# Router logits from raw rows and centred router weights, with the tokens turned between attention's last steps

### What is the reference?

```python
def _layernorm(x, axis=-1, eps=1e-05):          # no weights
    m = jnp.mean(x, axis=axis, keepdims=True)
    v = jnp.var(x, axis=axis, keepdims=True)
    return (x - m) / jnp.sqrt(v + eps)

def _L0_ffn_ref(x, Wg, W1, W2):                 # x: (T, 128), E = 8 experts
    logits = xt @ Wg                            # (T, 8)
    probs = softmax(logits)
    _, top_idx = top_k(probs.T, T // E)         # each expert takes T/8 tokens
    ...                                         # tok2exp and its weight for each token
    out = sum over e of gate[e] * (gelu(xt @ W1[e]) @ W2[e])

x = x + attention(_layernorm(x), qk, ov)
x = x + ffn(_layernorm(x), Wg, W1, W2)
x = x + mixer(x, ...)                           # with the dense feed-forward
x = x + ffn(_layernorm(x), Wg, W1, W2)
```

### What was edited?

- The router's weights are centred on chip. SP loads a copy of Wg, spread over all partitions (512 KB), behind ov; POOL adds up its 128 rows in seven halvings, scales by -1/128 and adds the result to Wg_s. Wg itself gets a semaphore of its own.
- Logits are taken from the raw rows X. In the first routed block the turns and the logits are put between attention's steps on PE and ACT: turn 0 behind step 14, turns 1 and 2 with logits 0 and 1 behind step 15, turn 3 inside step 16, the rest behind it. A turn waits for `a_fin` (the row is finished) and no longer for normed rows or factors. Banks 0 and 2 take the turned rows, bank 4 the logits.
- DVE runs steps 1 to 16 of attention without a break, then works out all 32 tiles' factors at once. `token_rows` and `later_tokens` are gone.
- In `route_ffn`, DVE multiplies the shifted logits by rs, ahead of Exp. Behind Exp, ACT writes the 32 tiles of normed rows into XN, and the store of XN waits for that.
- In the dense feed-forward `last_rows` is gone; PE's turns and logits move up by one group, and the turn waits for `d_x` (L1292's sum). `factors_of` copies the finished group's factors into rs and nmr.

```diff
+            sp.dma_start(wg_rows, Wg.rearrange("(a d) e -> a (d e)", a=1).broadcast_to([P, D * E])).then_inc(
+                s_router, 16)
...
-                ld(Wg_s[:, 0:E], Wg)
+                sp.dma_start(Wg_s[:, 0:E], Wg).then_inc(s_router, 16)
...
-                sp.wait_ge(f.turn.xs, NG)
+                sp.wait_ge(f.turn.xs, 1)
...
+            pool.wait_ge(s_router, 32)
+            half = D * E // 2
+            while half >= E:
+                ch.link(pool.tensor_tensor(wg_rows[:, 0:half], wg_rows[:, 0:half], wg_rows[:, half:2 * half], ALU.add))
+                half //= 2
+            ch.link(pool.tensor_scalar(wg_rows[:, 0:E], wg_rows[:, 0:E], -1.0 / D, None, ALU.mult))
+            pool.tensor_tensor(Wg_s[:, 0:E], Wg_s[:, 0:E], wg_rows[:, 0:E], ALU.add).then_inc(s_wide, 1)
...
@@ ScalarE @@
+            attend(FIRST + 2 * ATT_LOOP)
+            attend(B - 2)
+            tokens_turned(0)
+            attend(B - 1)
+            for g in range(1, 3):
+                tokens_turned(g)
+                kept_logits(g - 1)
+            attend(B)
+            for g in range(3, NG):
+                tokens_turned(g)
+                kept_logits(g - 1)
+            kept_logits(NG - 1)
...
                 A(pe, pe, ACT.Exp).then_inc(f.exps, 1)
+                for j in range(NT):
+                    last = A(XN[:, j, :], X[:, j, :], ACT.Identity, scale=rs[:, j:j + 1], bias=nmr[:, j:j + 1])
+                last.then_inc(f.turn.xs, 1)
...
@@ VectorE @@
-            norm_factors(slice(0, NT - GT), NT - GT)
-            token_rows(ffn[0], 0)
-            attend(B)
+            norm_factors(slice(0, NT), NT)
             dve.wait_ge(s_const, 1)
...
-                V.tensor_tensor(pe, logits, over_experts(tl), ALU.subtract).then_inc(f.shifted, 1)
+                ch.link(V.tensor_tensor(pe, logits, over_experts(tl), ALU.subtract))
+                V.tensor_tensor(pe, pe, over_experts(rs), ALU.mult).then_inc(f.shifted, 1)
...
+                if i >= BEHIND:
+                    at, tiles = slot(i, 1), slice((i - BEHIND) * GT, (i - BEHIND + 1) * GT)
+                    ch.step(V.tensor_copy(rs[:, tiles], rs2[:, at:at + GT]))
+                    ch.step(V.tensor_copy(nmr[:, tiles], nmr2[:, at:at + GT]))
...
-                last_rows(g - 1)
+            ch.wait()
             route_ffn(ffn[1], 1)
...
@@ TensorE @@
+            attend(FIRST + 2 * ATT_LOOP)
+            attend(B - 2)
+            tokens_turned(0)
+            attend(B - 1)
+            pe_.wait_ge(s_wide, 2)
+            for g in range(1, 3):
+                tokens_turned(g)
+                logits(g - 1)
+            turned_scores(B)
+            tokens_turned(3)
+            weighted(B)
+            logits(2)
+            for g in range(4, NG):
+                tokens_turned(g)
+                logits(g - 1)
+            logits(NG - 1)
...
@@ TensorE, dense feed-forward @@
-                pe_.wait_ge(ffn[1].turn.xs, g + 1)
-                pe_.wait_ge(p_xa, min(g + 5, NG))
+                pe_.wait_ge(d_x, g + 1)
+                pe_.wait_ge(p_xa, min(g + 4, NG))
...
-                if g >= BEHIND:
-                    logits(g - BEHIND)
+                if g > 1:
+                    logits(g - 2)
...
-                if g >= BEHIND - 1:
-                    tokens_turned(g - (BEHIND - 1))
+                if g > 0:
+                    tokens_turned(g - 1)
```

More of the change, by code:

```diff
@@ L417, in hybrid_kernel @@
         OUT_BANK = 4
+        TOKEN_BANK = (0, 2)
+        LOGIT_BANK = 4
         HIDDEN_BANK = (2, 6, 7, 1)
@@ L624, in _, with tokens_turned, kept_logits @@
                     attend(i * 2, FIRST + c)
-            for n in range(FIRST + 2 * ATT_LOOP, B + 1):
-                attend(n)
-            def kept_logits(f, g):
+            def tokens_turned(g):
+                act.wait_ge(ffn[0].turn.ps, g + 1)
+                A(xsT_t[g % 2], bank[TOKEN_BANK[g % 2]], ACT.Copy).then_inc(ffn[0].turn.xT, 1)
+            def kept_logits(g):
+                f = ffn[0]
                 act.wait_ge(f.logits, g + 1)
                 A(logits_s[:, :, g * GT:(g + 1) * GT],
-                  bank[7][:, 0:GT * WIDE].rearrange("p (q w) -> p w q", w=WIDE)[:, 0:E, :],
+                  bank[LOGIT_BANK][:, 0:GT * WIDE].rearrange("p (q w) -> p w q", w=WIDE)[:, 0:E, :],
                   ACT.Copy).then_inc(f.logits_s, 1)
[L635 to L641, removed]
+            attend(FIRST + 2 * ATT_LOOP)
[10 more added lines that the diff above has]
+            kept_logits(NG - 1)
             def route_ffn(f):
@@ L938, in _ @@
             ch.end()
-            for n in range(FIRST + 2 * ATT_LOOP, B):
+            for n in range(FIRST + 2 * ATT_LOOP, B + 1):
                 attend(n)
             ch.wait()
[L943 to L946, removed]
-            norm_factors(slice(0, NT - GT), NT - GT)
-            token_rows(ffn[0], 0)
-            attend(B)
-            dve.wait_ge(s_const, 1)
[L953 to L958, removed]
+            norm_factors(slice(0, NT), NT)
+            dve.wait_ge(s_const, 1)
             def route_ffn(f, n):
@@ L1331, in _, with turned_scores, weighted @@
             pe_.sem_inc(a_fin, 2)
+            def turned_scores(n, c=0):
+                r = 1 - (n + c) % 2 if isinstance(n, int) else 1 - c % 2
+                pe_.wait_ge(a_exp, n + c)
+                for k in range(3):
+                    last = tr(bank[1][:, k * P:(k + 1) * P], pr_a[:, r, k * P:(k + 1) * P], ident[:, :])
+                last.then_inc(a_pT_ps, 1)
+            def weighted(n, c=0):
+                r = 1 - (n + c) % 2 if isinstance(n, int) else 1 - c % 2
+                pe_.wait_ge(a_pT, n + c)
+                pe_.wait_ge(a_fin, n + c)
+                v = [uv_a[:, r, S + k * P:S + (k + 1) * P] for k in range(2)]
+                mm(bank[6 + r][:, 0:P], pT_a[:, r, 0:P], v[0], start=True, stop=True)
+                mm(bank[6 + r][:, P:S], pT_a[:, r, P:2 * P], v[0], start=True, stop=False)
+                mm(bank[6 + r][:, P:S], pT_a[:, r, 2 * P:3 * P], v[1], start=False, stop=True).then_inc(a_out_ps, 1)
             def attend(n, c=0):
@@ L1352, in attend @@
                 if has(-1):
[L1353 to L1356, removed]
+                    turned_scores(n, c)
                 if has(1):
@@ L1364, in attend @@
                 if has(-1):
[L1365 to L1371, removed]
+                    weighted(n, c)
             for n in range(-2, FIRST):
@@ L1377, in _, with tokens_turned @@
                     attend(i * 2, FIRST + c)
-            for n in range(FIRST + 2 * ATT_LOOP, B + 1):
-                attend(n)
+            def tokens_turned(g):
+                f = ffn[0]
+                pe_.wait_ge(a_fin, g * GB + (GB + 2))
+                if g > 1:
+                    pe_.wait_ge(f.turn.xT, g - 1)
+                for q in range(GT):
+                    last = tr(bank[TOKEN_BANK[g % 2]][:, q * P:(q + 1) * P], X[:, g * GT + q, :], ident[:, :])
+                last.then_inc(f.turn.ps, 1)
@@ new lines, in logits @@
+            def logits(g):
+                f = ffn[0]
+                pe_.wait_ge(f.turn.xT, g + 1)
+                if g > 0:
+                    pe_.wait_ge(f.logits_s, g)
+                for q in range(GT):
+                    last = mm(bank[LOGIT_BANK][:, q * WIDE:(q + 1) * WIDE], xsT_t[g % 2][:, q * P:(q + 1) * P],
+                              Wg_s[:, :], start=True, stop=True)
+                last.then_inc(f.logits, 1)
+            attend(FIRST + 2 * ATT_LOOP)
+            attend(B - 2)
@@ L1387, in normed_tokens @@
[L1387 to L1408, removed]
```

34 lines of the change are left out of this document (11 added, 23 removed).

### What did one profiled run look like?

How to read it: one execution, slowest core, us unless ns; L and a number is a source line. 1 busy time by engine, 2 the same in 40 slices (tenths; PEclk the granted TensorE clock), 3 DMA queues, 4 the chain that set the end, 5 groups by cost and what they waited for, 6 DMA issues and landing times.

```text
span 939.5 us, 13919 instructions
## 1 busy us (share of the span) xinstructions
PE 643.7 (69%) x4284; PEld 513.3 (55%) x4285; DVE 711.1 (76%) x1785; ACT 538.4 (57%) x1116; POOL 449.6 (48%) x301
## 2 busy tenths in 40 slices
PE   4996116874898767778787887778799971159600
PEld 3775006862343367677676776677677760058600
DVE  6877883446754689999999999999988757845311
ACT  1562002232667989999999999999654620013200
POOL 3000005637400059898989899898710000047474
PEclk9998556996999869999999999999999995559955
DMA  8001101332100123332333233333500002014333
GB/s 203 7 1 53 38 0 43 100 76 54 36 1 6 28 57 104 102 100 101 101 100 104 97 104 95 100 101 101 169 1 1 1 26 64 0 31 109 80 97 81
DMA packets 61778, 62.79 MB, mean 67 GB/s; under 512 B 9079, under 2 KB 42682, under 8 KB 61722
## 3 DMA queue, kind: packets, MB, share of 16 engines
q1 hardware_dynamic: 57178, 52.77, 19.3%
q0 software_dynamic: 4544, 9.32, 4.6%
HBM read 50.40 MB, written 11.67 MB: 66 GB/s over the span
## 4 chain that ended last, share of the span: by engine, by line
DVE 31%; ACT 26%; PE 21%; POOL 11%; issue 8%; DMA 3%; DVEq 0%; POOLq 0%; SPq 0%; ACTq 0%
ACT work L775 12%; DVE work L1232 12%; POOL work L567 6%; POOL r_zs L572 5%; ACT wfold L747 4%; DVE work L985 4%; ACT dBuT L747 4%; PE bank L1678 3%; DMA work<-normed_rows,source 2%; PE bank L1666 1%; PE decay_ps L1666 1%; PE bank L1457 1%; PE decay_ps L1468 1%; PE decay_ps L1625 1%; PE decay_ps L1546 1%
## 5 line engine op out<-in xcount | busy, mean ns | idle before, releaser
L1232 DVE TENSOR_TENSOR_SCAN work<-work,decay_ps 128x1024 f32<-128x1024 f32 x128 | 290.5, 2270 | 1.9 <-PE decay_ps L1582 1.9
L583 POOL TENSOR_TENSOR work<-work,C_bc 128x1024 f32<-128x1024 f32 x86 | 204.5, 2378 | 110.2 <-DVE work L1232 109.7
L567 POOL DMA_INDIRECT work<-normed_rows,source x78 | 74.9, 961 | 297.0 <-DVE source L1085 271.9
L775 ACT ACTIVATE work<-r_delta,Aneg 128x510 f32<-128x510 f32 x256 | 170.1, 712 | 9.0 <-DVE work L1232 7.5
L1595 PE MATMUL bank<-ident,work 128*128 128x128 f32 x1024 | 133.6, 274 | 0.1
L1595 PEld LDWEIGHTS bank<-ident,work 128*128 128x128 f32 x1024 | 116.7, 142 | 0.3 <-POOL work L583 0.3
L583 POOL TENSOR_TENSOR work<-work,win_s 128x1024 f32<-128x1024 f32 x42 | 99.9, 2378 | 11.0 <-DVE work L1232 11.0
L1582 PE MATMUL decay_ps<-ident,wfold 128*128 128x128 f32 x512 | 70.5, 282 | 37.4 <-DVE wfold L1224 24.5
L1582 PE MATMUL decay_ps<-ident,dBuT 128*128 128x128 f32 x512 | 69.5, 280 | 34.5 <-DVE dBuT L1224 34.5
L1582 PEld LDWEIGHTS decay_ps<-ident,wfold 128*128 128x128 f32 x512 | 56.8, 144 | 50.1 <-ACT wfold L747 41.7
L747 ACT ACTIVATE wfold<-duT,B_T 128x256 f32<-128x256 f32 x192 | 82.8, 494 | 1.4 <-PE decay_ps L1582 1.4
(11 more groups left out here) (262 smaller groups left out, 1268.6 us busy)
## 6 DMA issues: line engine op xcount, KB each, us to landing
C_bc<-routed_out SPq DMA_DIRECT2D x86, 256.0 KB, 3.1
win_s<-routed_out SPq DMA_DIRECT2D x42, 256.0 KB, 3.1
routed_out<-work SPq DMA_DIRECT2D x26, 192.0 KB
normed_rows<-r_zs SPq DMA_DIRECT2D x2, 2048.0 KB, 9.4
X<-in_L_attn_a_input_data SPq DMA_DIRECT2D x4, 512.0 KB, 5.7
r_du<-in_L_ffn_W SPq DMA_DIRECT2D x2, 1024.0 KB, 6.7
r_du<-in_L_ffn_W SPq DMA_DIRECT2D x4, 512.0 KB, 8.3
out<-X SPq DMA_DIRECT2D x8, 256.0 KB, 2.4
```

Source lines behind the costliest of these rows:

```text
L567: pool.indirect_dma_start(out=xin[:, i % 2, s, :], out_offset=None, in_=normed_rows, in_offset=bass.IndirectOffsetOnAxis(ap=source[:, k:k ...
L583: pool.tensor_tensor(h[:, m % 4], h[:, m % 4], col(C_bc[m % 3]).broadcast_to([P, NB, G]), ALU.mult).then_inc(c_hC, 1)
L775: last = A(o, d, ACT.Exp, scale=Aneg[:, b, n:n + 1])
L1232: V.tensor_tensor_scan(h[:, m % 4].rearrange("p b t -> p (b t)"), decay[:, m % 2].rearrange("p b t -> p (b t)"), decay_ps[:, m % 2].rearra ...
```

### How long did it take before?

| | us |
|---|---|
| median of three runs (lowest, highest) | 940.75 (940.24, 942.75) |
| the profiled execution | 941.38 |
| span of its trace | 939.5 |
| busy: DVE, PE, ACT, POOL | 711.1, 643.7, 538.4, 449.6 |

### Did it help?

The edit saved 1.2% of the run time.

The changed kernel takes 930.33 us (median of four runs, 929.94 to 930.70) against 941.12 us for the kernel before on the same chip: 10.8 us less by the medians. The ratio is 0.9878 with a 95% interval of 0.9861 to 0.9895, which is 11.5 us less (9.9 to 13.1). The forecast was 929.0 with a range of 926.5 to 933.0. The profiled execution took 929.94, its span is 928.0. So the direction and the size came out, and the time lies 1.3 above the forecast. The traces show one term of that size, 1.44, that stands in the prediction under the wrong price.

A forecast was written before the change was run, and what follows sets the result against it. The chain of waits into both routings, not a busy engine, was taken as the bound. 8.6 + 3.45 - 0.3 = 11.75 off the profiled 941.38 gives 929.6, expected median 929.0, range 926.5 to 933.0.

The forecast's parts named there:

- The layout of the first block: Attention's end to first routing: groups 1.48 us apart, maximum at 83.8 instead of 92.84; gain 9.0, 8.6 after the multiplication.
- the slack of 3.4: First block: DVE's factors end at 80.4, 3.4 us ahead of the maximum, so PE and ACT set the end.
- The multiplication: First routing, on DVE ahead of Exp: multiplying by rs is new on the path and costs 0.46 us.
- The additions: Attention's start: POOL's centring, about 3.3 us, costs DVE 0.3 by two or three hits; bounds 0 and 3.3.
- third rival: Attention's start: POOL's additions lock DVE out, costing 3.0 us more, time 932.0; chance 0.08.
- The second block: Dense feed-forward to second Exp: loop ends 1.30 later, turn and logits hidden, Exp 774.0 instead of 777.45; gain 3.45.
- The cover of ACT's rows: Behind Exp: rows 13.2 and store 9.4 us are hidden, 23 us spare; past that each us counts in full.
- The sum: Whole kernel: 8.6 + 3.45 - 0.3 = 11.75 us of gain.
- first: First block: PE's clock falls for part of 67 to 84; four groups cost 5.1 more, time 934.1; chance 0.10.
- fourth rival: First block: clock falls at step 15 and stays low to the last logits; slower than before, 943.7; chance 0.03.
- second: Dense feed-forward: PE's loop waits for DVE at each earlier turn; costs up to 3.45, time 932.5; chance 0.05.
- fifth: Attention's end: interleaved turns block ACT or PE until attention slips by what is won; no gain, chance 0.02.

The follow-up runs named there:

- experiment 1: Changed kernel without POOL's nine centring instructions (spread copy still loaded, routers get raw weights): 928.29 us, ratio 0.9850 to the kernel before.
- experiment 2: Changed kernel with weights centred by one PE product and an ACT copy, without spread copy or POOL additions: 930.24 us, ratio 0.9866 to the kernel before.
- 6: Changed kernel with the first block's logits in two PSUM banks by turns instead of one: 928.65 us, ratio 0.9869 to the kernel before.
- 7: Changed kernel with both the centring on PE and the two logit banks: 928.48 us, ratio 0.9858 to the kernel before.

### Why was the prediction right, and where it was not?

- **The layout of the first block: right.** A gain of 9.0 was laid out step by step, and every step of it stands in the trace at its place plus 1.7 to 1.8: the turns, the groups at 1.48, the slack of 3.4, the clock at 1.00. Without the additions the maximum starts at 83.70 (experiment 1) and 84.07 (experiment 2); 83.8 was forecast. The multiplication costs 0.46, as taken from the subtraction's row.
- **The additions: the mis-sized term.** The step "two or three such hits make 0.3" failed. It measured 1.74 (1.5 to 1.9 by the two kernels without them). The bounds of 0 to 3.3 held it, but the 0.3 was taken from a row with another kind of POOL instruction beside DVE (DVE's 0.29 beside POOL's table making), and the prediction has no row with POOL's additions beside such DVE instructions. Against the third rival I wrote that DVE has pauses when POOL starts; the trace of before, read at 19 us, shows the opposite, DVE writing the normed rows of a sequence that PE waits for. About half of this rival's price came true (1.44 of 3.0); it had a chance of 0.08. Also POOL's nine instructions took 4.6 us, from 18.79 to 23.42, and not 3.3: the small ones have a price that columns don't tell (0.22 to 0.25 for 8 columns). Still DVE lost less than half of POOL's time: 1.38 in the pair and 0.28 in L877, beside the first three halvings, and 0.1 beside the small ones.
- **The lock between POOL and DVE.** The Trainium skill (SBUF — State Buffer, Who interferes with whom) lets whoever of DVE and GpSimd issues first, where the two contend, hold the shared ports for a whole instruction. The prediction drew on its line on DVE instructions with two SBUF inputs. The same list also counts `tensor_scalar`, when its operands meet the conditions of a mode with two ports, among the instructions that can take these ports. It was two of these that were held longest here: 1.18 and 0.88 us, each to within 0.1 of the end of POOL's addition. The trace agrees with a lock for whole instructions. It does not show in which mode the two ran, and POOL is seen to come first in the first pair only (by 0.17; in the second DVE's record starts 0.07 ahead of POOL's).
- **The second block: right, with its reasons.** 3.45 forecast, 3.46 in the traces, 3.87 with the change undone there. PE's loop ends 1.29 later, counted from POOL's first product (forecast 1.30). The chain lies on DVE alone, the copies take 0.25, the table load ends at 763.29, ahead of Exp, as said.
- **The cover of ACT's rows: right, and shown on both sides.** Twice costs nothing that can be measured (0.6 us), four times costs 13.3 per block, where 13.5 had been worked out from the cover.
- **The sum: 11.75 forecast, 10.25 earned by the traces.** That is 6.79 at the first Exp (forecast 8.3) and 3.46 in the second block (forecast 3.45); of the 1.50 that lack, 1.44 are the additions'. The spans differ by more, 11.5, because of two things that are not the change's: the kernel before lost 1.7 in its gather loop in the execution that was traced, which its second execution did not, and the wait between the two gather loops of the second block happened to be 0.6 longer in the changed one (11.49 against 10.87 us; over all traces here it lies between 10.9 and 11.9). The medians' 10.8, with 9.9 to 13.1 by the interval, fits the earned sum. It would fit the forecast 11.75 as well, so it is the traces and not the times that show the wrong term. The earned sum also holds for the one execution of the kernel before that the prediction was worked out from; against the other it would be 2.6 more. That the median came out within 1.3 of the forecast is therefore in part luck: the two traced executions of the kernel before differ by more than that, 1.5 in the span.
- **The rivals.** The clock did not fall between 67 and 85 us (first and fourth rival); it fell at 20 to 25, beside the additions, where it was not on the path. Inside the dense loop PE did not wait for DVE (second). The change does what it says (fifth): attention's last sum comes at 77.06, 75.3 forecast plus the 1.74.

What stays open: why PE's clock was low at 25 to 30 us in one execution of the kernel before and not in the other, and how often it is. And the gain of experiments 2, 6 and 7 is plain in the traces (1.5, 1.5 and 3.5 us at the first Exp), but by the times of the runs it is not settled.

### What carries over to other kernels?

Work that one moves to an idle engine is not free if it holds up what another engine does at that very moment, as POOL's additions did with DVE's rows here: read the timeline at the time when it will run, not the engine's idle share. A layout on paper, with each engine's order and the least distance of two groups taken from rows, came out to a tenth of a microsecond here. What shifted it lay ahead of it, so follow the chain through the stretch ahead as well. Raw inputs with the norm's factor applied behind a small product take a string of stages off the path, and the normed rows, if still wanted, can be made where another engine's search covers them: here 25 us of them fit and 50 did not.

### What did the runs show of the hardware?

- A POOL addition of 128x512 float32 (1.26 us) held a DVE `tensor_scalar` of 128x128 that began 0.17 later until its own end: 1.18 instead of 0.34. The next pair did the same (0.72 and 0.88). POOL's nine instructions in a chain took 4.6 us, where 1016 columns at the mixer's rate would be 2.4.
- One gather that landed 4.36 us after its issue, in a loop that issues one each 1.25, made POOL wait twice, 2.06 and 0.43 us where it usually pauses for 0.30; the loop took some 1.7 longer than in the other execution of the same kernel.
- Two executions of the kernel before differ by 2.63 us at the first Exp. What differs in their rows is PE's granted clock: 0.66 against 1.00 at 25 to 30 us, although PE had stood idle for the same 2.24 us just before in both, and 0.50 against 0.74 at 80 to 85. The first of these cost 1.4 us, the second 1.0.
- In the seven traces with the additions the clock at 20 to 25 us is 0.66 to 0.72, in the five without them 1.00; in the changed kernel PE had waited 2.05 us for DVE's rows, against 1.17 in the kernel before.
